# The q and k projections of the experts as three float32r products, with a new order of jobs

**Trace summary.** The page is one execution under the profiler, slowest core; times in us unless marked ns, Lnnn a source line. Parts: engine busy times, 40 slices in busy tenths (PEclk is TensorE's granted clock), DMA queues, the critical chain, the costliest instruction groups (busy, mean ns, idle before and its releaser), DMA issues. The chain is left out here.

```text
span 2282.7 us, 33574 instructions
## 1 busy us (share of the span) xinstructions
PE 2153.9 (94%) x12708; PEld 1142.7 (50%) x12708; DVE 1620.6 (71%) x2073; ACT 1434.8 (63%) x1766; POOL 682.1 (30%) x606
## 2 busy tenths in 40 slices
PE   6988899999999999999999999999999999397999
PEld 3676444444444444444444444444444433265887
DVE  5657777777777777777777777777777773575432
ACT  2432467777776777777777777777777768245542
POOL 2312033333333343333333333333333332022000
PEclk9989799999999999999999999999999989698999
DMA  2003122222222222222222223222222220100000
GB/s 72 1 19 108 55 92 87 77 79 96 89 90 82 99 77 78 89 92 91 88 98 77 79 77 109 88 84 80 96 79 83 81 73 27 68 1 1 10 10 19
DMA packets 99833, 159.82 MB, mean 70 GB/s; under 512 B 27464, under 2 KB 27848, under 8 KB 99144
## 3 DMA queue, kind: packets, MB, share of 16 engines
q1 hardware_dynamic: 99672, 157.67, 20.2%
HBM read 33.74 MB, written 3.15 MB: 16 GB/s over the span
## 5 line engine op out<-in xcount | busy, mean ns | idle before, releaser
L1221 DVE TENSOR_REDUCE experts_nmx<-ps 128x2 f32<-128x1024 f32 x1024 | 1228.9, 1223 | 373.2 <-PE ps L1061 373.1
L1174 ACT ACTIVATE experts_prob<-ps 128x1024 f32<-128x1024 f32 x1024 | 1020.1, 1024 | 363.1 <-PE ps L1075 359.4
L1091 PE MATMUL ps<-experts_prob,experts_vs 128*32 128x512 f32 x4096 | 543.7, 609 | 2.0 <-ACT experts_out_sb L1210 1.0
L1061 PE MATMUL ps<-experts_ks,experts_qs 48*128 48x512 f32 x2048 | 446.3, 443 | 12.2 <-DVE experts_nmx L1221 9.1
L1075 PE MATMUL ps<-experts_qs,experts_ks 50*128 50x512 f32 x2048 | 445.9, 443 | 11.1 <-DVE experts_nmx L1221 5.5
L1075 PEld LDWEIGHTS ps<-experts_qs,experts_ks 50*128 50x128 f32 x2048 | 193.1, 186 | 293.5 <-issue 169.7
L1061 PEld LDWEIGHTS ps<-experts_ks,experts_qs 48*128 48x128 f32 x2048 | 194.9, 187 | 274.9 <-issue 120.6
L1350 POOL TENSOR_TENSOR experts_parts<-experts_raw,experts_parts 128x512 fp32r<-128x512 f32 x128 | 163.5, 1279 | 525.1 <-PE ps L1075 525.1
L1111 PE MATMUL ps<-main_xnT,expert_weights_wqk 128*128 128x256 f32 x1024 | 266.5, 399 | 4.4 <-ACT experts_raw L1183 2.9
L1111 PEld LDWEIGHTS ps<-main_xnT,expert_weights_wqk 128*128 128x128 f32 x1024 | 183.5, 191 | 77.5 <-issue 42.9
L1374 POOL TENSOR_TENSOR experts_nd<-experts_nd 128x512 f32<-128x512 f32 x64 | 81.8, 1278 | 351.6 <-DMA experts_nd<-kept 341.1
(11 more groups left out here) (174 smaller groups left out, 1633.1 us busy)
## 6 DMA issues: line engine op xcount, KB each, us to landing
experts_qs<-experts_parts SPq DMA_DIRECT2D x384, 128.0 KB, 2.8
experts_ks<-experts_parts SPq DMA_DIRECT2D x384, 128.0 KB, 2.8
experts_nd<-experts_out_sb SPq DMA_DIRECT2D x128, 128.0 KB
experts_nd<-kept SPq DMA_DIRECT2D x128, 128.0 KB
expert_weights_wqk<-in_e_qk SPq DMA_DIRECT2D x8, 514.0 KB, 4.1
experts_qs<-experts_nm SPq DMA_DIRECT2D x256, 8.0 KB
main_x<-in_x SPq DMA_DIRECT2D x4, 512.0 KB, 6.7
expert_weights_wv<-in_e_v SPq DMA_DIRECT2D x8, 256.0 KB, 4.2
```

Of the source, the lines that this page charges most:

```text
L1061: last = nc.tensor.matmul(pair_of("maxima", m, a)[:, j, :], qs[m % 2][rows, slot, q * P:(q + 1) * P], ks[m % 2][rows, slot, :], start=True ...
L1091: last = nc.tensor.matmul(OUT[32 * j:32 * (j + 1), :], vs[m % 2][:, k, G4 * g + j, :, :].rearrange("p d a -> p (d a)"), prob[:, k, j, :], ...
L1174: nc.scalar.activation(prob[:, k, 2 * p:2 * p + 2, :], pair_of("attend", m, a), ACT.Exp, scale=DH ** -0.5)\
L1221: nc.vector.tensor_reduce(nmx[:, q, :, slot], pair_of("maxima", m, a), AX.X, ALU.max, negate=True)\
```

**Old kernel.**

- time, median of 3 runs: 2285.94 us (2283.45 to 2288.33)
- profiled execution, time: 2284.45 us
- profiled execution, span: 2282.7 us
- PE busy: 2153.9 us (94%)
- DVE busy: 1620.6 us (71%)
- ACT busy: 1434.8 us (63%)
- POOL busy: 682.1 us (30%)
- granted PE clock, mean: 0.971

**Reference program.**

```python
def expert_step(acc, params):
    qw, qb_, kw, kb_, vw, vb_, ow, ob_, g = params
    q = (x @ qw.T + qb_).reshape(B, S, H, Dh).transpose(0, 2, 1, 3)
    k = (x @ kw.T + kb_).reshape(B, S, H, Dh).transpose(0, 2, 1, 3)
    v = (x @ vw.T + vb_).reshape(B, S, H, Dh).transpose(0, 2, 1, 3)
    scores = jnp.einsum('bhqd,bhkd->bhqk', q, k) * scale
    p = jax.nn.softmax(scores, axis=-1)
    o = jnp.einsum('bhqk,bhkd->bhqd', p, v)
    o = o.transpose(0, 2, 1, 3).reshape(B, S, E) @ ow.T + ob_
    return (acc + o * g[..., None], None)
```

**Modification.** A q or k job becomes three groups of float32r products of 512 columns: high weights by high x, high weights by low x, low weights by high x, two products each, all summed in the same PSUM bank. So a job has six products in place of four. The high and low parts of x are made once a pair (`split_x`) and those of the weights once an expert (`split_w`), both on GpSimd by a cast and a subtraction of 128 x 1024 elements. The raw weights are loaded into the buffer in which the gated output biases are made, so that each load waits until those have been used. The q and k biases become a tensor of their own, and the output biases are loaded per expert. The first splits are made in the layer norm: the weights on GpSimd, x by one more copy on ScalarE and one subtraction on VectorE. `PLAN` is new throughout.

```diff
-def layernorm_stage(nc, t, name, load):
+def layernorm_stage(nc, t, name, weights):
...
+        @block.gpsimd
+        def _(pool):
+            weights.split(nc, pool, 0)
...
+            dve.wait_ge(kept, 1)
+            dve.wait_ge(weights.xh_made, 1)
+            nc.vector.tensor_tensor(weights.xl[:], t.xnT[:, :, 0:S], weights.xh[:].bitcast(F32), ALU.subtract)\
+                .then_inc(weights.x_split, 1)
...
+                if b == 0:
+                    last.then_inc(kept, 1)
+                    nc.scalar.copy(weights.xh[:], t.ps[:, 0:KC, :]).then_inc(weights.xh_made, 1)
...
+    ("maxima", 2, 5), ("move_max", 0, 0), ("project", 3, 0, 0), ("project", 3, 0, 1), ("project", 3, 0, 2),
+    ("attend", 1, 0),
...
+    ("maxima", 2, 22), ("values", 1, 6), ("attend", 1, 15), ("max_taken", 2, 0),
+    ("maxima", 2, 23), ("split_x", 0, 0), ("attend", 1, 16), ("row_max", 2, 0),
...
+    ("maxima", 2, 26), ("project", 3, 3, 0), ("project", 3, 3, 1), ("project", 3, 3, 2),
+    ("maxima", 2, 27), ("attend", 1, 18), ("attend", 1, 19), ("project_v", 2, 1, 0), ("project_v", 2, 1, 1),
+    ("maxima", 2, 28), ("evacuate", 1, 1), ("project_v", 2, 1, 2), ("project_high", -1, 3),
+    ("project_v", 2, 1, 3),
+    ("maxima", 2, 29), ("values_taken", 2, 1), ("attend", 1, 20), ("move_split", 2, 0), ("split_low", -1, 3), ("split_w", -1, 0),
...
+    def split(self, nc, pool, e):
+
+        raw = self.gated[:]
+        pool.wait_ge(self.wqk_in, 16 * (e + 1))
+        nc.gpsimd.tensor_copy(self.w_high[:], raw).then_inc(self.wh_made, 1)
+        pool.wait_ge(self.wh_made, e + 1)
+        nc.gpsimd.tensor_tensor(self.w_low[:], raw, self.w_high[:].bitcast(F32), ALU.subtract).then_inc(self.w_split, 1)
...
-                    r.wait(raw_ready, project_count, m, 3)
-                    load(wqk, io["e_qk"][m // B + 1], wqk_in)
+                    r.wait(misc_made, misc_count, m, "project", 3)
+                    r.wait(biased, lambda m: BIASED_BEFORE[m] + 1, m)
+                    load(gated[:], io["e_qk"][m // B + 1], wqk_in)
...
             def project(r, m, a, i):
-                (c, w), (half, kc) = divmod(a, 2), divmod(i, 2)
+                c, w = divmod(a, 2)
                 if i == 0:
                     shared(r, "project", m, a)
-                    if m % B == 0 and a == 0:
-                        r.wait(wqk_in, lambda m: 16 * (m // B + 1), m)
-                col = ((w * KC + c) * KC + kc) * P
-                tok, n = (m % B) * S + half * S // 2, S // 2
-                last = nc.tensor.matmul(SH[:, half * n:(half + 1) * n], wqk[:, col:col + P], t.xnT[:, kc, tok:tok + n],
-                                        start=kc == 0, stop=kc == KC - 1)
-                if i == PIECES - 1:
+                    if a == 0:
+                        r.wait(x_split, lambda m: m + 1, m)
+                        if m % B == 0:
+                            r.wait(w_split, lambda m: m // B + 1, m)
+                weights, x = ((w_high, xh), (w_high, xl), (w_low, xh))[i]
+                for kc in range(KC):
+                    col = ((w * KC + c) * KC + kc) * P
+                    last = nc.tensor.matmul(SH, weights[:, col:col + P], x[:, kc, :], start=i == 0 and kc == 0,
+                                            stop=i == 2 and kc == KC - 1)
+                if i == PIECES["project"] - 1:
                     last.then_inc(misc_made, 1)
...
+            def split_x(r, m, _):
+                if m == 0:
+                    return
+
+                r.wait(misc_made, misc_count, m - 1, "project", 3)
+                x = t.xnT[:, :, (m % B) * S:(m % B + 1) * S]
+                nc.gpsimd.tensor_copy(xh[:], x).then_inc(xh_made, 1)
+                r.wait(xh_made, lambda m: m + 1, m)
+                nc.gpsimd.tensor_tensor(xl[:], x, xh[:].bitcast(F32), ALU.subtract).then_inc(x_split, 1)
+
+            def split_w(r, m, _):
+                if m % B == B - 1 and m < PAIRS - 1:
+                    weights.split(nc, pool, m // B + 1)
```

More of the change, by code:

```diff
@@ L255, in _ @@
                     last.then_inc(turned, 1)
-def layernorm_stage(nc, t, name, load):
+def layernorm_stage(nc, t, name, weights):
     with ExitStack() as stack:
         sc = Scope(nc, name, stack)
-        std_ready, xn_ready, turned, inverse = sc.sems("std_ready xn_ready turned inverse")
+        std_ready, xn_ready, turned, inverse, kept = sc.sems("std_ready xn_ready turned inverse kept")
         xn = sc.sb("xn", [P, T, D])
@@ L267, in _ @@
         def _(sp):
-            load(sp)
+            weights.load_first(sp)
+        @block.gpsimd
+        def _(pool):
+            weights.split(nc, pool, 0)
         @block.vector
@@ L284, in _ @@
                     act.wait_ge(turned, b * KC + c + 1)
-                    nc.scalar.copy(t.xnT[:, c, b * S:(b + 1) * S], t.ps[:, b * KC + c, :])
+                    last = nc.scalar.copy(t.xnT[:, c, b * S:(b + 1) * S], t.ps[:, b * KC + c, :])
+                if b == 0:
+                    last.then_inc(kept, 1)
+                    nc.scalar.copy(weights.xh[:], t.ps[:, 0:KC, :]).then_inc(weights.xh_made, 1)
         @block.tensor
@@ L699 @@
 PLAN = (
[L700 to L742, removed]
+    ("maxima", 2, 0), ("invert", 0, 0), ("attend", 0, 25), ("max_split", 1, 1), ("attend", 0, 26), ("add", -1, 1, 0),
@@ new lines @@
+    ("add", -1, 1, 1), ("add", -1, 1, 2), ("add", -1, 1, 3), ("attend", 0, 27),
+    ("maxima", 2, 1), ("attend", 0, 28), ("project_high", -1, 0), ("values", 0, 10), ("evacuate", 0, 2),
+    ("maxima", 2, 2), ("values", 0, 11), ("attend", 0, 29), ("attend", 0, 30), ("added_up", -1, 1),
+    ("maxima", 2, 3), ("values", 0, 12), ("values", 0, 13), ("move_out", -1, 1),
+    ("maxima", 2, 4), ("attend", 0, 31),
+    ("maxima", 2, 5), ("move_max", 0, 0), ("project", 3, 0, 0), ("project", 3, 0, 1), ("project", 3, 0, 2),
@@ new lines @@
+    ("attend", 1, 0),
+    ("maxima", 2, 6), ("values", 0, 14), ("project_taken", 3, 0), ("attend", 1, 1),
+    ("maxima", 2, 7), ("attend", 1, 2), ("project", 3, 1, 0), ("project", 3, 1, 1), ("project", 3, 1, 2),
+    ("load_qk", 1, 0), ("split_low", -1, 0),
+    ("maxima", 2, 8), ("project_high", -1, 1), ("project_taken", 3, 1), ("attend", 1, 3), ("move_out", -1, 2),
+    ("norm", -4, 0), ("evacuate", 0, 3),
+    ("maxima", 2, 9), ("values", 0, 15), ("row_max", 1, 1),
+    ("maxima", 2, 10), ("attend", 1, 4), ("split_low", -1, 1), ("norm", -4, 1), ("project_high", -1, 2),
@@ new lines @@
+    ("maxima", 2, 11), ("max_taken", 1, 1), ("values", 1, 0), ("move_split", 1, 1), ("attend", 1, 5),
+    ("maxima", 2, 12), ("values", 1, 1), ("attend", 1, 6),
+    ("maxima", 2, 13), ("values", 1, 2), ("attend", 1, 7),
+    ("maxima", 2, 14), ("attend", 1, 8), ("invert", 0, 1), ("move_out", -1, 3), ("project", 3, 2, 0),
+    ("project", 3, 2, 1), ("project", 3, 2, 2),
+    ("maxima", 2, 15), ("project_taken", 3, 2), ("attend", 1, 9), ("keep", -1, 0),
+    ("maxima", 2, 16), ("values", 1, 3), ("attend", 1, 10), ("spread", -1, 0),
@@ new lines @@
+    ("maxima", 2, 17), ("keep", -1, 1), ("project_v", 2, 0, 0), ("project_v", 2, 0, 1), ("attend", 1, 11),
+    ("maxima", 2, 18), ("project_v", 2, 0, 2), ("max_split", 2, 0), ("project_v", 2, 0, 3), ("evacuate", 1, 0),
+    ("attend", 1, 12),
+    ("maxima", 2, 19),
+    ("maxima", 2, 20), ("values", 1, 4), ("attend", 1, 13), ("values_taken", 2, 0), ("move_max", 0, 1),
+    ("maxima", 2, 21), ("values", 1, 5), ("attend", 1, 14), ("split_low", -1, 2),
+    ("maxima", 2, 22), ("values", 1, 6), ("attend", 1, 15), ("max_taken", 2, 0),
@@ new lines @@
+    ("maxima", 2, 23), ("split_x", 0, 0), ("attend", 1, 16), ("row_max", 2, 0),
+    ("maxima", 2, 24), ("move_out", 0, 0),
+    ("maxima", 2, 25), ("values", 1, 7), ("spread", -1, 1), ("attend", 1, 17), ("project_taken", 3, 3),
+    ("maxima", 2, 26), ("project", 3, 3, 0), ("project", 3, 3, 1), ("project", 3, 3, 2),
+    ("maxima", 2, 27), ("attend", 1, 18), ("attend", 1, 19), ("project_v", 2, 1, 0), ("project_v", 2, 1, 1),
+    ("maxima", 2, 28), ("evacuate", 1, 1), ("project_v", 2, 1, 2), ("project_high", -1, 3),
@@ L743 @@
+    ("project_v", 2, 1, 3),
+    ("maxima", 2, 29), ("values_taken", 2, 1), ("attend", 1, 20), ("move_split", 2, 0), ("split_low", -1, 3), ("split_w", -1, 0),
+    ("values", 1, 8), ("attend", 1, 21),
+    ("maxima", 2, 30), ("attend", 1, 22), ("add", 0, 0, 0), ("add", 0, 0, 1), ("add", 0, 0, 2), ("attend", 1, 23),
+    ("maxima", 2, 31), ("added_up", 0, 0), ("attend", 1, 24), ("add", 0, 0, 3), ("values", 1, 9),
 )
 ROUTE_BEFORE = {("project", 0, 2, 0): [("route_hidden", None, b) for b in range(B)] + [("route_norm", None, b) for b in range(B)],
-                ("project_taken", 1, 0): [("route_turn", None, b) for b in range(B)],
+                ("maxima", 0, 0): [("route_turn", None, b) for b in range(B)],
@@ L752 @@
     ROUTE_BEFORE["maxima", 1, 2 + 4 * i] = [("route_pick", None, i)]
-FIRST_AFTER = {("maxima", 0, 2): ("project", 1, 0), ("maxima", 0, 5): ("project", 1, 1),
```

(87 more changed lines are left out.)

**Predicted.** TensorE was taken to bound the experts; 1.7 us saved a pair over 30 to 32 pairs, 51 to 54 us, less 6 us for splits and waits, gave 2240 us, 8 times in 10 between 2222 and 2262.

**Outcome.** Change in run time: +1.4%.

The kernel after takes 2316.82 us (median of 4 runs, 2313.19 to 2320.87) beside 2285.37 us for the kernel before: ratio 1.0137, 95% interval 1.0117 to 1.0157. It became slower, and the time lies above the forecast range. The profiled execution has a span of 2311.4 us.

A forecast was written before the change was run, and what follows sets the result against it.

The forecast's parts named there:

- So I expect little waiting there: Between a pair's last job and the next pair's first: two GpSimd splits take about 9.5 us, with about 17 us available.
- case of late splits: Strongest way to slower: TensorE waits out 3.8 us in each of 32 pairs, 122 us less 54 saved, about 2354 us.
- As many changes between scores and other jobs as the old one, so I give it no price: New order of TensorE's jobs: 26 changes a round, counted in both orders, so no cost was set for it.
- The saving: TensorE's q and k jobs: about 1.5 us each, saving 0.43; four save 1.7 us a pair, 51 to 54 us in all.
- The layer norm: 6 us taken off for splits in the layer norm and at the stage's ends, and a few waits in the order.
- The way to slower that was named: Splits come late and TensorE waits 3.8 us in each of 32 pairs, about 2354 us; slower at all had chance 0.06.

**Why the prediction was wrong.**

The forecast was 2240 us, between 2222 and 2262; the kernel takes 2316.8. The main cause is one place in GpSimd's order: the split of the next expert's weights stands behind a subtraction that waits 7.4 us for scores of an earlier pair, so that TensorE stands still for 4.7 us at each of the seven changes of expert and runs at half clock behind each. With these two steps swapped, and nothing else, the kernel takes 2268.7 us, 48.1 less, and is faster than the kernel before (ratio 0.9916).

The span of the profiled execution grew by 28.7 us, and first and last starts of the stage's steps account for nearly all of it. The exponentials of the last attend (the second making of the scores) start 27.8 us later than before: 4.4 us because the first maximum is later, 20.3 because the last attend lags further behind the last maximum (53.7 us for 33.4), and 3.1 because the maxima take 1712.1 us from first to last in place of 1709.0. With the swap the maxima take 1666.7 us. So the change saves 42.3 us there, and the late weights took 45.4 back, more than all of it. Even with the swap the time stays above the forecast range, by the price of the order at the stage's end and a saving that was sized too large.

- **"So I expect little waiting there" failed.** The prediction set two splits and the work between them, 9.5 us, against 17 us until the next pair's first job. The durations were about right (1.04 and 2.37 us for a split, and with the steps swapped 7.5 us for two splits and the work between them, from 355.37 to 362.85); what was left out is that GpSimd takes its steps in order, and that a step ahead of the split has a wait of its own. This could have been read from the page of before: its row of that subtraction says that GpSimd stood idle ahead of it for 525.1 us in all, over 128 of them, and for what. The row stands below this list. A GpSimd at 36% busy was no proof of room: its idle time lay inside a wait, with the split queued behind it.
- **A stop of TensorE was priced at its own length.** The forecast's case of late splits added up the waits alone. But at each stop the granted clock fell to half: 41 us at 1.2 GHz, in 28.7 of which TensorE was busy, about 14 us lost by estimate. The waits come to 33.1 us, the swap that removes them and the half clock gave 48.1.
- **"As many changes between scores and other jobs as the old one, so I give it no price" failed.** Rounds (the work of one pair) with the new order alone are nearly as long as before (213.5 us for four, against 213.0). But that order alone made the kernel 2307.2 us beside 2287.2 (ratio 1.0092): it lets the maxima run further ahead of the attends, so that the attends, which end the stage, start and end 20 us later. An order has a price at the start and the end of a stage that a count per round doesn't show. With float32r products and early splits the lag is the same: 54.2 us in the new order, 33.4 in the old one. That the old order was still not the faster one there (2274.6 us against 2268.7) comes from its maxima, which took 1691.9 us from first to last against 1666.7; why the products are worth less in it stays open.
- **The saving was sized too large, in the round more than in the job.** The estimate was 1.5 us for a job of six products, 1.7 us saved a pair, 51 to 54 us in all. The job came near it: the trace has 1.56 us, and a pair's jobs go from about 7.9 us to about 6.3 with the early split in the new order. But a round gained only 1.2 us (53.24 to 52.07, averages over 16), and the maxima 42.3 us from first to last. The score products around the jobs took longer (20.2 us a pair before, 20.4 in the new order alone, 20.5 with the float32r jobs and the early split), which is part of the difference; why they did is not shown. That the products do save time in the new order was right: from the order alone (2307.2 us) to the order with the products and an early split (2268.7 us) it is 38.5 us, with the layer norm's extra time in it.
- **The layer norm** was given a part of 6 us for all ends and waits; the first maximum starts 4.4 us later, which alone takes up most of it; the stage's end, which the same 6 us were to hold, cost 20.3.
- **The way to slower that was named**, a late split in every one of the 32 pairs, did not come: the split of x is in time in every round, and only the seven splits of weights are late. The stated mechanism, splits that come late, was the right one to fear; it came at the changes of expert alone, and through the order of GpSimd's steps.

The row that shows the wait, in the groups of the page of the kernel before (count, then busy us and mean ns, then idle before it and what ended it):

```profile
L1350 POOL TENSOR_TENSOR experts_parts<-experts_raw,experts_parts 128x512 fp32r<-128x512 f32 x128 | 163.5, 1279 | 525.1 <-PE ps L1075 525.1
```

**What to carry to other kernels.**

Before work is put into an engine's idle time, look up what that idle time waits for and where in the engine's order the new step stands: time inside a wait can be used only by steps ahead of it. A stop of TensorE in a stretch where it had been busy without a gap cost more than its length here, since the granted clock fell with it: seven stops of 4.7 us, 33 in all, were worth 48 us. And a new order of a software pipeline is to be priced at the start and the end of the stage as well as per round: compare how far the stage that ends last lags behind the first.

**What the runs showed of the hardware.**

VectorE was held up by GpSimd for the length of one GpSimd instruction. In the layer norm of the kernel after, 16 subtract-and-scale operations of 128 x 256 have a median of 404 ns, but one takes 2504, from 170.41 to 172.91; beside it GpSimd ran its subtraction of 128 x 1024 from 170.42 for 2.34 us. In the kernel before, the longest of the 16 is 411; in the three other kernels with this split in the layer norm one takes 2503 to 2507 ns again. The line of the kernel after (minimum, median, maximum ns), and GpSimd's beside it:

```profile
L107 DVE TENSOR_SCALAR ln_xn<-main_x,main_x_mv,main_rstd x16: 400/404/2504, 167.4 to 175.1; 128x256 f32<-128x256 f32 x16
```

```profile
170.42 2.34 POOL L880 TENSOR_TENSOR expert_weights_w_low<-expert_weights_gated,expert_weights_w_high 128x1024 fp32r<-128x1024 f32 x1
```

The Trainium skill, "SBUF — State Buffer", section "Who interferes with whom", says that VectorE's second pair of ports is shared with GpSimd and is an exclusive lock, held for a whole instruction; the trace agrees, with 2504 ns beside 404. The small cast of the maxima on VectorE shows the same. It took 315 ns on average in the kernel before, and 545 and 935 in the two kernels with early splits, in the new order and in the old. In the last of these, the five casts with no GpSimd instruction beside them take 170 to 181 ns; the 28 that begin during GpSimd's subtraction of x take 1402 to 1429 ns, and each ends 35 to 41 ns after that subtraction. One of them, from 662.88 to 664.30, beside a subtraction that ends at 664.27:

```profile
661.90 2.37 POOL L1389 TENSOR_TENSOR expert_weights_xl<-main_xnT,expert_weights_xh 128x1024 fp32r<-128x1024 f32 x1
...
662.88 1.42 DVE L1277 CAST experts_nms<-experts_nmx 128x32 fp32r<-128x32 f32 x1
```
